# Shared copies, tiles in parts and a later wait at both ends of the inverse transform of a two-layer spectral kernel

**Profiler page.** How to read it: one execution, slowest core, us unless ns; L and a number is a source line. 1 busy time by engine, 2 the same in 40 slices (tenths; PEclk the granted TensorE clock), 3 DMA queues, 4 the chain that set the end, 5 groups by cost and what they waited for, 6 DMA issues and landing times. The chain is left out here.

```text
span 1304.9 us, 31849 instructions
## 1 busy us (share of the span) xinstructions
PE 1213.7 (93%) x13232; PEld 752.3 (58%) x13232; DVE 789.6 (61%) x1020; ACT 505.9 (39%) x783; POOL 530.1 (41%) x492
## 2 busy tenths in 40 slices
PE   4999999999999799965799999999999999999994
PEld 2665666566566599965665555455555545555441
DVE  5887786778676676778534444545445454454543
ACT  1444444444444598850334233142332414324210
POOL 6877777777775398871211011110201112011000
PEclk9999999999999899997999999999999999999997
DMA  9989888988887266726638999999999999999997
GB/s 366 350 329 345 329 324 330 340 314 349 330 339 207 51 124 125 132 41 181 179 118 345 425 418 426 426 423 426 428 424 423 426 425 429 422 426 424 417 427 309
DMA packets 148009, 426.45 MB, mean 327 GB/s; under 512 B 98304, under 2 KB 98432, under 8 KB 131504
## 3 DMA queue, kind: packets, MB, share of 16 engines
q1 hardware_dynamic: 138272, 288.71, 59.7%
q0 software_dynamic: 9616, 135.88, 25.2%
HBM read 290.35 MB, written 134.22 MB: 325 GB/s over the span
## 5 line engine op out<-in xcount | busy, mean ns | idle before, releaser
L1237 PE MATMUL ps<-work_mem,ct 128*128 128x512 f32 x1024 | 478.8, 606 | 7.0 <-DVE right_mem L1293 4.0
L683 DVE BATCH_NORM_STATS2 right_mem<-work_mem 128x512 f32 (+1 forms) x512 | 307.0, 679 | 102.1 <-DMA work_mem<-x 101.6
L1237 PEld LDWEIGHTS ps<-work_mem,ct 128*128 128x128 f32 x1024 | 182.6, 190 | 197.6 <-issue 142.9
L1293 DVE TENSOR_TENSOR right_mem<-ps,right_mem 128x1024 f32<-128x1024 f32 x128 | 156.4, 1224 | 224.3 <-PE ps L1237 163.9
L1264 ACT COPY work_mem<-ps 128x512 f32<-128x512 f32 x256 | 137.4, 589 | 352.5 <-PE ps L1222 352.4
L515 PE MATMUL ps<-work_mem,ct 128*32 128x512 f32 x1024 | 247.8, 604 | 0.0
L1293 DVE TENSOR_TENSOR left_mem<-ps,left_mem 128x1024 f32<-128x1024 f32 x128 | 156.6, 1224 | 108.3 <-PE ps L1237 103.6
L1222 PEld LDWEIGHTS ps<-ct,work_mem 64*128 64x128 f32 x2048 | 126.2, 190 | 94.9 <-issue 94.7
L473 POOL TENSOR_TENSOR right_mem<-work_mem 128x1024 f32<-128x1024 f32 x64 | 153.1, 2392 | 63.8 <-PE ps L523 46.5
L473 POOL TENSOR_TENSOR ct<-work_mem 128x1024 f32<-128x1024 f32 x64 | 153.4, 2396 | 39.4 <-PE ps L523 39.0
L1222 PE MATMUL ps<-ct,work_mem 64*128 64x128 f32 x2048 | 150.1, 287 | 3.0 <-ACTq L942 2.7
(11 more groups left out here) (125 smaller groups left out, 1170.5 us busy)
## 6 DMA issues: line engine op xcount, KB each, us to landing
work_mem<-x SPq DMA_DIRECT2D x128, 1024.0 KB, 9.0
left_mem<-x POOLq DMA_DIRECT2D x32, 2048.0 KB, 14.5
right_mem<-x POOLq DMA_DIRECT2D x32, 2048.0 KB, 14.9
out<-left_mem SPq DMA_DIRECT2D x32, 2048.0 KB, 15.5
out<-right_mem SPq DMA_DIRECT2D x32, 2048.0 KB, 13.0
work_mem<-w SPq DMA_DIRECT2D x64, 256.0 KB, 4.9
work_mem<-v SPq DMA_DIRECT2D x40, 64.0 KB, 2.3
spec_mem<-idx POOLq DMA_DIRECT2D x2, 207.5 KB, 4.9
```

The lines of the kernel that those rows point to most:

```text
L683: last = nc.vector.bn_stats(bn[:, 4 * i + 2 * k + wh, 6 * g:6 * g + 6], xr[:, 2 * wh:2 * wh + 2, :, CG * g:CG * g + CG])
L1237: last = nc.tensor.matmul(bank(2 * (e % 2) + d), bh[:, P * t:P * t + P], uu[:, 1024 * j + 512 * d:1024 * j + 512 * d + 512], start=True, s ...
L1293: nc.vector.tensor_tensor(piece, bank(2 * (e % 2), 2), piece, ALU.add).then_inc(y_taken[e % 2], 1)
```

**Old kernel.**

| what | value |
|---|---|
| median of 3 runs | 1310.77 us |
| the profiled execution: its own time, its span | 1306.77 us, 1304.9 us |
| busy over the span: PE, DVE, ACT, POOL | 93%, 61%, 39%, 41% |
| DMA, GB/s over the span | 325 |
| DMA, GB/s, 760.00 to 820.00 us, and 1240.00 to 1287.00 us | 429, 428 |
| DMA, GB/s, 1287.00 to 1294.00 us, and 1294.00 to 1299.00 us | 243, 400 |
| DMA share, 1299.00 to 1306.00 us | 0.03 |
| PE busy, 700.00 to 1180.00 us | 480 of 480 us |
| VectorE waits for `right_mem<-x` (DMA), 1220 to 1290 us | 13.7 us, 4 times, longest 4.6 us |

**Reference program.**

```python
def _gn(v, G=16, eps=1e-5): ...   # mean and variance over H, W and the group's channels

def conv0(x, w1, w2):              # B, H, W, C = 16, 256, 256, 32; M1 = M2 = 32
    x_ft = rfftn(x, axes=(1, 2), norm='ortho')
    out_ft[:, :M1, :M2]  = einsum('bxyi,ioxy->bxyo', x_ft[:, :M1, :M2], w1)
    out_ft[:, -M1:, :M2] = einsum('bxyi,ioxy->bxyo', x_ft[:, -M1:, :M2], w2)
    return irfftn(out_ft, s=(H, W), axes=(1, 2), norm='ortho')

def conv1(x, w_re, w_im, idx0, idx1):
    x_sel = rfft2(x, axes=(-3, -2))[:, idx0, idx1, :]
    y_fft[:, idx0, idx1, :] = einsum('bfi,fio->bfo', x_sel, w_re + 1j * w_im)
    return irfft2(y_fft, axes=(-3, -2))

x = x + conv0(_gn(x), w1, w2)
x = x + conv1(_gn(x), w_re, w_im, idx0, idx1)
```

**Patch.** In the block ahead of the inverse the last two `save_transposed` (j = 2 and 3) are split: ScalarE keeps plane d = 0, VectorE copies plane d = 1. At the inverse's start VectorE also takes half of the first unit's PSUM copies (the eight of `u[1]`). The first turn's two tiles are stored in 4 and 2 parts, the last turn's in 1 and 4; the last tile is loaded in two halves, the second with a semaphore of its own. SyncE's and VectorE's loops over p are cut down, with the first (SyncE) and the last pass (both) written out. SyncE's wait for all stores moves from the end of the inverse's block into the last block: at the head of the branch's body and again behind the branch.

```diff
@@ -930,14 +931,14 @@
                                                stg[j % 2][:, d, s].rearrange("p a k l y -> p (a k l y)"), ident)
                 last.then_inc((tr1_ready if d == 1 else tr0_ready)[j % 2], 1)
-        def save_transposed(act, p, j, first_bank):
+        def save_transposed(eng, copy, p, j, first_bank, planes=(0, 1)):
             m = 3 - j
-            for d in range(2):
+            for d in planes:
                 n = 2 * (j % 2) + d
-                act.wait_ge((tr1_ready if d == 1 else tr0_ready)[j % 2], 2 * p + j // 2 + 1)
-                nc.scalar.copy(pl[:, :, d, 16 * m:16 * m + 16].rearrange("p o n -> p n o"),
-                               bank(first_bank + n).rearrange("p (n o) -> p n o", o=C)).then_inc(tr_saved[n], 1)
+                eng.wait_ge((tr1_ready if d == 1 else tr0_ready)[j % 2], 2 * p + j // 2 + 1)
+                copy(pl[:, :, d, 16 * m:16 * m + 16].rearrange("p o n -> p n o"),
+                     bank(first_bank + n).rearrange("p (n o) -> p n o", o=C)).then_inc(tr_saved[n], 1)
         with nc.Block() as block:
...
@@ -1039,7 +1040,7 @@
                     nc.scalar.mul(xl[k][:, :, :, 0, :].rearrange("p h y b -> p (h y) b"),
                                   xl[k][:, :, :, 2, :].rearrange("p h y b -> p (h y) b"), -1.0).then_inc(xl_neg[k], 1)
                     if n in (5, 7):
-                        save_transposed(act, 0, (n - 5) // 2, 0)
+                        save_transposed(act, nc.scalar.copy, 0, (n - 5) // 2, 0)
                 for k in range(2):
                     act.wait_ge(yl_added[k], NGX // 2)
...
@@ -1050,7 +1051,7 @@
                 nc.scalar.copy(dst[:, 0, :, :, 1, :], src[:, :, :, 0:16]).then_inc(stg_ready[1], 1)
                 nc.scalar.mul(dst[:, 0, :, :, 0, :], src[:, :, :, 16:32], -1.0).then_inc(stg_ready[1], 1)
                 for j in (2, 3):
-                    save_transposed(act, 0, j, 0)
+                    save_transposed(act, nc.scalar.copy, 0, j, 0, (0,))
             @block.vector
             def _(dve):
...
@@ -1159,12 +1160,18 @@
                             res = ps[C * m:C * m + C, 1024:1024 + 2 * B].rearrange("p (r b) -> p r b", r=2)
                             last = nc.vector.tensor_tensor(acc, res, acc, ALU.add)
                         last.then_inc(singles_added, 1)
+                for j in (2, 3):
+                    save_transposed(dve, nc.vector.tensor_copy, 0, j, 0, (1,))
         out_p = out.rearrange("b (t p) (v w) c -> b v t p (w c)", p=P, w=P)
         turns = 2 * B
+
+        FIRST_PARTS, LAST_PARTS = (4, 2), (1, 4)
+        extra = [FIRST_PARTS[0] - 1, FIRST_PARTS[1] - 1, 0, 0]
+        stores = [B + extra[0], B + extra[1], B + LAST_PARTS[0] - 1, B + LAST_PARTS[1] - 1]
         def place(m):
...
@@ -1174,15 +1181,26 @@
             @block.sync
             def _(sp):
-                with sp.Fori(0, B // 2) as p:
+                def store(p, n, t, parts=1):
+
+                    s, step = 2 * (n % 2) + t, 4 // parts
+                    for e in range(0, 4, step):
+                        last = e + step - 1
+                        sp.wait_ge(y_taken[last % 2], 16 * p + 4 * n + 2 * t + last // 2 + 1)
+                        cols = slice(1024 * e, 1024 * (last + 1))
+                        sp.dma_start(out_p[p + (B // 2) * (n % 2), n // 2, t][:, cols],
+                                     ring[s][:, cols]).then_inc(out_stored[s], 16)
+
+                for n in range(4):
+                    for t in range(2):
+                        store(0, n, t, FIRST_PARTS[t] if n == 0 else 1)
+                with sp.Fori(1, B // 2 - 1) as p:
                     for n in range(4):
                         for t in range(2):
-
-                            sp.wait_ge(y_taken[1], 16 * p + 4 * n + 2 * t + 2)
-                            sp.dma_start(out_p[p + (B // 2) * (n % 2), n // 2, t],
-                                         ring[2 * (n % 2) + t]).then_inc(out_stored[2 * (n % 2) + t], 16)
+                            store(p, n, t)
                 for n in range(4):
-                    sp.wait_ge(out_stored[n], 16 * B)
+                    for t in range(2):
+                        store(B // 2 - 1, n, t, LAST_PARTS[t] if n == 3 else 1)
             @block.gpsimd
             def _(pool):
...
@@ -1190,8 +1208,11 @@
                     batch, wh = place(m)
                     for t in range(2):
                         s = 2 * (m % 2) + t
-                        pool.wait_ge(out_stored[s], 16 * (m // 2))
-                        pool.dma_start(ring[s], x_p[batch, wh, t]).then_inc(xd_in[s], 16)
+                        pool.wait_ge(out_stored[s], 16 * (m // 2 + extra[s]))
+                        for h in range(2 if (m, t) == (turns - 1, 1) else 1):
+                            cols = slice(2048 * h, 2048 * h + 2048) if (m, t) == (turns - 1, 1) else slice(0, 4096)
+                            pool.dma_start(ring[s][:, cols], x_p[batch, wh, t][:, cols]).then_inc(
+                                (xd_in[s], half_in)[h], 16)
                 for p in range(B // 2):
                     if p + 1 < B // 2:
...
@@ -1255,8 +1276,8 @@
             @block.scalar
             def _(act):
-                def save_u(unit, e):
-                    for a in range(2):
+                def save_u(unit, e, parts=(0, 1)):
+                    for a in parts:
                         m = 2 * unit + a
                         act.wait_ge(u_banked[a], 8 * unit + e + 1)
                         if e == 0 and m >= 3:
...
@@ -1265,33 +1286,51 @@
                                        bank(4 + 2 * a + e % 2).rearrange("p (c w) -> p w c", c=4)).then_inc(u_saved[a], 1)
                 for e in range(8):
-                    save_u(0, e)
+                    save_u(0, e, (0,))
                 for p in range(B // 2):
                     for e in range(8):
                         save_u(2 * p + 1, e)
                     if p + 1 < B // 2:
                         for j in range(4):
-                            save_transposed(act, p + 1, j, 4)
+                            save_transposed(act, nc.scalar.copy, p + 1, j, 4)
                         for e in range(8):
                             save_u(2 * p + 2, e)
             @block.vector
             def _(dve):
-                with dve.Fori(0, B // 2) as p:
+                def save_first(e):
+
+
+                    dve.wait_ge(u_banked[1], e + 1)
+                    nc.vector.tensor_copy(u[1][:, :, 4 * e:4 * e + 4],
+                                          bank(6 + e % 2).rearrange("p (c w) -> p w c", c=4)).then_inc(u_saved[1], 1)
+
+                def add(p, n, t, parts=1):
+
+                    s = 2 * (n % 2) + t
+                    dve.wait_ge(xd_in[s], 16 * (2 * p + n // 2 + 1))
+                    for j in range(4):
+                        e = 4 * t + j
+                        if parts == 2 and j == 2:
+                            dve.wait_ge(half_in, 16)
+                        if e == 7:
+                            dve.wait_ge(u_used[n % 2], 2 * p + n // 2 + 1)
+                        else:
+                            r = 4 if e % 2 == 0 else 3
+                            dve.wait_ge(y_banked[e % 2], 4 * r * p + r * n + e // 2 + 1)
+                        piece = ring[s][:, 1024 * j:1024 * j + 1024]
+                        nc.vector.tensor_tensor(piece, bank(2 * (e % 2), 2), piece,
+                                                ALU.add).then_inc(y_taken[e % 2], 1)
+
+                for e in range(8):
+                    save_first(e)
+                with dve.Fori(0, B // 2 - 1) as p:
                     for n in range(4):
                         for t in range(2):
-                            s = 2 * (n % 2) + t
-                            dve.wait_ge(xd_in[s], 16 * (2 * p + n // 2 + 1))
-                            for j in range(4):
-                                e = 4 * t + j
-                                if e == 7:
-                                    dve.wait_ge(u_used[n % 2], 2 * p + n // 2 + 1)
-                                else:
-                                    r = 4 if e % 2 == 0 else 3
-                                    dve.wait_ge(y_banked[e % 2], 4 * r * p + r * n + e // 2 + 1)
-                                piece = ring[s][:, 1024 * j:1024 * j + 1024]
-                                nc.vector.tensor_tensor(piece, bank(2 * (e % 2), 2), piece,
-                                                        ALU.add).then_inc(y_taken[e % 2], 1)
+                            add(p, n, t)
+                for n in range(4):
+                    for t in range(2):
+                        add(B // 2 - 1, n, t, 2 if (n, t) == (3, 1) else 1)
...
@@ -1337,6 +1376,8 @@
             @block.sync
             def _(sp):
                 with sp.If(sp.value_load(not_disc[0:1, 0:1]) > 0):
+                    for n in range(4):
+                        sp.wait_ge(out_stored[n], 16 * stores[n])
```

(1 more changed line is left out.)

**After the run.** About level: a run takes 0.39% less time than it did.

The changed kernel takes 1306.8 us (median of 20 runs, 1301.67 to 1310.53) where the kernel before took 1311.7 us on the same chips (20 runs, 1306.27 to 1317.82). The ratio is 0.9961, with a 95% interval of 0.9947 to 0.9975: 5.1 us less, between 3.3 and 7.0. The forecast was 7.8 us less (1310.8 to 1303.0), with a range up to 1307.5.

A forecast was written before the change was run, and what follows sets the result against it. TensorE and DMA were both taken as near their limits, with DMA binding from 1240 us on. Gains of 6.9 us at the end and 1.4 at the start, 8.3, less 0.5, gave 1303.0 us, range 1299.5 to 1307.5.

The forecast's parts named there:

- The moved wait: End of program: SyncE's 3.9 us wait for TensorE through the branch runs beside the stores; barrier about 1292, plus 6 us, 1298.
- the fetching of the branch's code: Branch at the end: 0.5 us taken off the gain because its code must be fetched beside full DMA queues.
- Quarter stores and the halved last load together: End of the inverse: quarter stores fill the DMA gap, last byte lands near 1296 instead of 1299, 3.0 us sooner.
- The last tile loaded in halves: Last turn: pieces follow at their 1.7 us rhythm, so the last add ends near 1291.4 instead of 1293.0.
- The shared plane copies: Ahead of the inverse: two of ScalarE's four plane copies on idle VectorE end about 1.0 us sooner, shifting the whole pass.
- The shared copies in front of the first sum over kx: First 128 matmuls (10.93 us): ScalarE's paired copies set the later pace; sharing them gives perhaps 0.4 us.
- The first tiles stored in parts: First turn: stores start up to 7 us sooner, but GpSimd's next load waits for its staging; gain 0.
- The rival, new code of the written-out passes stalling VectorE and TensorE: Last passes: code fetched under saturated DMA; several VectorE stalls cost over 8 us, about 1314 us; slower given 0.04.

**Why the change gained, and less than was forecast.**

The forecast was 7.8 us less, with a range of 1299.5 to 1307.5 us; the kernel took 1306.8, 5.1 us (0.39%) less. That lies inside the range, 0.7 us from its slow end. The direction was right, and so was the tail as the place of the gain; the size came out a third smaller, as two of the steps gained nothing. That the number still fell inside the range is owed to the range's width and not to those steps.

The main cause is the tail. From the end of the last add to the end of the program 11.9 us passed before and 5.8 after. Before, the last 2 MB store landed 6.4 us behind the add, and only then came the barrier and the branch, 4.8 us until TensorE was through. With nothing changed but the moved wait and the last store in four parts, the tail was 6.2 us and the kernel 4.5 us faster (ratio 0.9966, 0.9947 to 0.9984), as much as the whole change within the intervals. The forecast's own positions had the tail go from 11.9 to 6.6 us (1291.4 to 1298), so this part came out a little better than forecast.

Point by point:

- **The moved wait was forecast to hide the branch beside the stores.** It does: from the last landing to the end of the program 1.5 us passed instead of 5.5, 4.0 less where the forecast had 3.9. But it isn't for nothing. Moved alone the wait shortened the tail from 11.9 to 9.6 us only (ratio 0.9985), because beside a whole 2 MB store TensorE took 8.5 us to get through the branch, and 4.8 us in the changed kernel, where the stores are quarters. I had taken half a microsecond for the fetching of the branch's code; it was 3.7 beside a whole store, and 0 to 1.7 beside quarters in the five kernels that had both. The rows show it: the one 16 KB packet of the DMA queues named instruction started 2.1 us behind the barrier in the kernel before and 5.7 us behind it beside the whole store, and in all eight kernels TensorE was through the branch 2.5 to 2.8 us behind that start. What each of the two parts is worth alone is less sure than what both are together: with all of the change but the moved wait, the trace showed the tail 4.1 us longer than in the changed kernel, while the times (0.9964) showed no loss. That contradiction is open.
- **Quarter stores and the halved last load together were to bring the last landing 3.0 us forward (1299 to 1296), 1.6 of them by a sooner last add.** Counted from the first add into the tile before, SyncE saw the last store landed after 22.2 us instead of 22.6: 0.4 us. The quarters did their part: counted from the end of the last add, the landing came 4.3 us behind (1302.4 to 1306.7) instead of 6.4 (1293.0 to 1299.4), 2.1 us sooner where the forecast's own positions give 1.4. The halved load undid most of it.
- **The last tile loaded in halves was to end the last add 1.6 us sooner. This step failed:** counted from the arrival of the tile before it, the last add ended 17.9 us later instead of 16.2, 1.8 us more with the hundredths. I had let the second half land when the whole load did. But the two queues took turns by packet, 86 to 92 packets in 5 us, so that 8 KB rows beside the 16 KB rows of a store got 0.65 MB of 2.16 where 16 KB rows got 1.08 of 2.13. The second half came 15.6 us after the tile before, its last 0.07 MB in a straggle of 5 us; loaded whole, the tile came after 10.1 us and the last add ended after 16.3. It isn't so every time: with the halves kept and GpSimd's two ring loads moved behind the barrier, the last add ended after 14.8 us, 1.4 sooner than before, with as much of the load still to come when the competing store was issued. What decides between the two is open.
- **The shared plane copies were to start the inverse 1.0 us sooner. This step failed too:** I read the chain as ending in ScalarE's copies, and didn't ask what else the barrier waited for. GpSimd's drain ended with the landing of its own ring load, at the same 651.8 us as the copies, so taking copies away could gain nothing. The layers' last add to TensorE's start took 5.0 to 6.3 us in the three kernels without shared copies and 6.7 to 7.6 in the four with them. With the two ring loads moved behind the barrier it took 3.9 us, and TensorE began 0.55 us behind the last copy. That the start came later is not shown to be the shared copies' doing. In all seven kernels the second of these loads landed 13.3 to 13.7 us behind its issue; what differed is how long ahead of the end of the layers' last add it was issued, 9.1, 9.1 and 7.9 us in the three without shared copies and 6.7 to 7.8 in the four with them. Why that distance differs is open.
- **The shared copies in front of the first sum over kx were to give 0.4 us.** From TensorE's first sum over ky to its first over kx 11.6 us passed before and 11.1 after: 0.5 us. In all kernels without shared copies it was 11.6 to 11.9, in all with them 10.2 to 11.1. The granted clock in this stretch differs too (0.82 on average before, 0.76 after), so the copies' own share is rather more than the 0.5.
- **The first tiles stored in parts were to bring nothing, as the head start is lost at GpSimd's staging.** Nearly so. Counted from TensorE's start, the first reload was issued at 22.4 us instead of 26.8, and the third at 56.2 instead of 56.8: of 4.4 us ahead, some 0.5 were left. GpSimd waited for TensorE at its staging 4.3 us longer instead (12.8 against 8.5). From TensorE's start to the last turn's first tile the four kernels with shared copies and these parts, beside the changed one, took 622.0 to 623.0 us, the changed one 623.8, and the three without 624.5 to 624.9, 0.7 to 2.9 us less, of which the 0.5 above is a part.
- **The rival, new code of the written-out passes stalling VectorE and TensorE,** shows nowhere: that same stretch, 624.5 us in the kernel before, was at most 0.4 us longer in the kernel with SyncE's written-out last pass alone, and shorter in all that had VectorE's too.

As a sum over the profiled pair: the tail brought 6.1 us (2.1 by the earlier landing, 4.0 between the landing and the end, 5.5 to 1.5), the inverse's middle 0.7; the last turn lost 1.8 and the start 1.7, where 1.6 and 1.0 were to be gained. That is 3.3 us from the layers' last add on, beside 4.9 us between the medians; the forward pass ahead varies by more than the difference between the two.

**What to carry to other kernels.**

Ask of a barrier which engine comes last and what its drain waits for, before work is taken from the engine that the chain names; two that end in the same tenth of a microsecond are both on the path. A load cut into 8 KB rows lost bandwidth here to a store with 16 KB rows that ran beside it, so ask what will run beside a transfer before cutting it. The branch cost least beside little DMA traffic: hide such a branch behind stores in small pieces, and measure it there and not in the quiet.

**What the runs showed of the hardware.**

- In the block ahead of the inverse, GpSimd's drain lasted until the loads that GpSimd had issued had landed. In seven kernels it ended 0.2 us behind the landing of the second ring load; without these loads it took 1.2 us instead of 4.2 to 6.8. At the end of the inverse's block it ended 2.5 to 2.6 us behind the last landing in all eight kernels, for a reason that isn't shown. SyncE's drain with its stores in flight took 0.1 us or less.
- While two DMA queues both had work for all engines they moved about equal numbers of packets, 66 to 65 with both at 16 KB and 86 to 92 with one at 8 KB, and so bytes in the ratio of the packets' sizes.
- The way through the skipped branch took TensorE 4.5 and 4.8 us with DMA idle, 4.8 to 6.5 beside quarter stores and 8.5 beside a 2 MB store with 16 KB rows; it ended 2.5 to 2.8 us behind the start of the one 16 KB packet of the DMA queues named instruction each time.
- A 2 MB load as two loads of 64 partitions kept its half share of the packets, but both queues together fell from some 430 to between 279 and 360 GB/s for 5 us.
- After TensorE had stood still for 5.5 us, the clock granted to it averaged 0.58 over the next 5 us, and eight matmuls took 6.69 us that took 3.70 where the pause was 1.25 us.
